# Packed codes kept one tile later, and a shorter rank computation with scatters ahead of the verdict, in a four-layer graph network kernel

**Profile.** How to read it: one execution, slowest core, us unless ns; L and a number is a source line. 1 busy time by engine, 2 the same in 40 slices (tenths; PEclk the granted TensorE clock), 3 DMA queues, 4 the chain that set the end, 5 groups by cost and what they waited for, 6 DMA issues and landing times. The chain is left out here.

```text
span 5836.0 us, 51241 instructions
## 1 busy us (share of the span) xinstructions
PE 2351.9 (40%) x11409; PEld 1558.3 (27%) x11605; DVE 3321.4 (57%) x8620; ACT 2163.0 (37%) x4543; POOL 3550.6 (61%) x3677
## 2 busy tenths in 40 slices
PE   3333434136667762555566546667660000000000
PEld 1111111015555550344444424445440000000000
DVE  4777777557777765787888666666651121212211
ACT  5566555125555552455455334545440000000000
POOL 0000000377777776777777777777777777777776
PEclk7676666558888785667676667888885555555555
DMA  7777777153332324222232242333322222222222
GB/s 308 287 291 287 290 287 285 57 120 79 76 78 76 78 75 99 70 71 73 75 74 71 67 105 76 78 77 79 77 72 57 58 58 59 60 59 60 61 61 55
DMA packets 292751, 646.01 MB, mean 111 GB/s; under 512 B 88818, under 2 KB 214518, under 8 KB 284319
## 3 DMA queue, kind: packets, MB, share of 16 engines
q0 software_dynamic: 120064, 261.12, 18.4%
q1 hardware_dynamic: 126368, 335.60, 16.0%
q10 hardware_dynamic: 46088, 46.68, 2.3%
HBM read 569.26 MB, written 73.85 MB: 110 GB/s over the span
## 5 line engine op out<-in xcount | busy, mean ns | idle before, releaser
L868 POOL DMA_INDIRECT region<-table,region x2217 | 2161.9, 975 | 684.4 <-issue 676.8
L916 POOL DMA_INDIRECT region<-table,region x1073 | 1021.8, 952 | 328.7 <-issue 326.6
L1241 PE MATMUL banks<-region,eq_or_turned 128*128 128x128 f32 x5632 | 962.4, 327 | 336.7 <-ACT eq_or_turned L1103 270.6
L1241 PEld LDWEIGHTS banks<-region,eq_or_turned 128*128 128x128 f32 x5632 | 850.1, 232 | 482.5 <-ACT eq_or_turned L1103 424.0
L1681 DVE TENSOR_REDUCE agg<-region 128x128 f32<-128x2176 f32 (+15 forms) x64 | 265.6, 4150 | 1152.8 <-DMA region<-table,region 1152.8
L844 POOL DMA_INDIRECT sorted_records<-region,rank_u x64 | 62.1, 971 | 1122.2 <-issue 1122.2
L1103 ACT ACTIVATE eq_or_turned<-banks 128x512 f32<-128x512 f32 x704 | 413.9, 593 | 541.1 <-PE banks L1229 537.8
L1531 DVE TENSOR_REDUCE agg<-region 128x128 f32<-128x2176 f32 (+10 forms) x148 | 564.9, 3817 | 0.9
L1143 ACT ACTIVATE region<-row 128x128 f32<-128x128 f32 x64 | 19.8, 309 | 1393.7 <-DMA row<-kept 1393.6
L1229 PE MATMUL banks<-ident,region 128*128 128x128 f32 x2816 | 515.6, 320 | 43.5 <-DVE region L1622 43.4
L1598 DVE CUSTOM_DVE_ANT_0 region<-banks,region 128x512 f32<-128x512 f32 x704 | 480.9, 683 | 63.6 <-ACT region L1074 60.1
(11 more groups left out here) (182 smaller groups left out, 3313.6 us busy)
## 6 DMA issues: line engine op xcount, KB each, us to landing
region<-adj SPq DMA_DIRECT2D x64, 4096.0 KB, 12.6
region<-table,region POOLq DMA_INDIRECT x3290, 2.5
kept<-new ACTq DMA_DIRECT2D x192, 130.0 KB, 2.1
row<-kept SPq DMA_DIRECT2D x192, 130.0 KB, 2.1
codes<-row ACTq DMA_DIRECT2D x64, 256.0 KB, 5.7
region<-table SPq DMA_DIRECT2D x3, 4224.0 KB, 21.2
row<-sorted_records SPq DMA_DIRECT2D x64, 129.0 KB
region<-kept SPq DMA_DIRECT2D x100, 65.0 KB
```

The lines of the kernel that those rows point to most:

```text
L868: nc.gpsimd.indirect_dma_start(gath[x_.g][:, k, :], None, table[x_.l], bass.IndirectOffsetOnAxis(idx_all[:, x_.n, k:k + 1], 0)).then_inc(g ...
L916: nc.gpsimd.indirect_dma_start(gath_last[n % 2][:, k, :], None, table[3], bass.IndirectOffsetOnAxis(idx_all[:, n, k:k + 1], 0)).then_inc(g ...
L1241: last = nc.tensor.matmul(acc_ps, w_eT[:, q % 2, j * P:(j + 1) * P], w_h[:, 4 * c + j, 0:F], start=(c == 0 and j == 0), stop=(c == QUADS - ...
```

**Timings so far.**

- median of 3 runs: 5836.36 us (5835.15 to 5845.24)
- profiled execution, its own time and its span: 5837.85 us, 5836.0 us
- stretch from 200 to 900 us (first stage): busy PE / DVE / ACT / POOL: 281.70 / 513.85 / 416.48 / 0.00 us
- same stretch: granted TensorE clock, DMA share, GB/s: 0.69, 0.74, 287
- first stage ends (last merge on VectorE): about 1070.7 us
- rank and verdict: about 1070.7 to 1106 us
- 64 scatters of the sorted records on POOL: 1107.87 to 1189.2 us
- GpSimd issues of indirect DMAs in the layers (L868, L916): 3183.7 us busy

**Task.**

```python
h = jnp.maximum(_layernorm(x, axis=-1), 0.0)
x = x + elu(softmax(where(adj > 0, leaky_relu(h@W@a1 + (h@W@a2).T), NEG)) @ (h @ W))   # layer 0
h = jnp.maximum(_layernorm(x, axis=-1), 0.0)
x = x + elu(hW + (thresholded, rescaled softmax over neighbours) @ hW)                 # layer 1
h = jnp.maximum(_layernorm(x, axis=-1), 0.0)
x = x + softmax(where(adj > 0, leaky_relu(s_i + s_j.T), NEG)) @ h                      # layer 2
h = jnp.maximum(_layernorm(x, axis=-1), 0.0)
x = x + max(h over the neighbours)                                                     # layer 3
```

**Change tried.** In the first stage `keep_codes` of tile t-1 now stands at the end of ScalarE's work for tile t, behind that tile's `make_mask`, its `rstd`, its ReLU and its copies; the last tile's follows the loop. In the rank computation VectorE no longer copies the totals out of PSUM and no longer subtracts them from the scan: the scan reads PSUM directly, and TensorE's second product uses `before` (`tri` minus 1), waiting for the end of the scan instead of the end of the copy. The 64 scatters are issued by GpSimd once the ranks are there, ahead of its wait for the verdict.

```diff
--- before.py
+++ after.py
@@ -259,6 +259,7 @@
         cls = sb("cls", [P, C])
         limit = sb("limit", [P, C])
         tri = sb("tri", [P, P], BF16)
+        before = sb("before", [P, P], BF16)
         ones_b = sb("ones_b", [P, P], BF16)
         ones_f = sb("ones_f", [P, P])
         ident = sb("ident", [P, P])
@@ -359,9 +360,9 @@
         s_kept = sem("s_kept")
         tab_nat = sems("tab_nat")
         code_kept, code_left = sem("code_kept"), sem("code_left")
-        dv, tot_ps, tot_sb, tri_ps, bad_ps, verdict_done = (
-            sem("dv"), sem("tot_ps"), sem("tot_sb"), sem("tri_ps"), sem("bad_ps"), sem("verdict_done"))
-        sorted_out = sem("sorted_out")
+        dv, tot_ps, scan_done, tri_ps, bad_ps, verdict_done = (
+            sem("dv"), sem("tot_ps"), sem("scan_done"), sem("tri_ps"), sem("bad_ps"), sem("verdict_done"))
+        sorted_out, rank_done, before_set = sem("sorted_out"), sem("rank_done"), sem("before_set")
 
         idx_first, idx_rest, row_in, own_in, g_in = sem("idx_first"), sem("idx_rest"), sems("row_in", 3), sems("own_in", 3), sems("g_in", 3)
         g_last, x_new, sums_read = sems("g_last"), sem("x_new"), sem("sums_read")
@@ -835,14 +836,15 @@
             pool.wait_ge(const_pool, 16)
             for at, v in ((0, -2.0 ** 24), (32, -2.0 ** 22), (64, 2.0 ** 6)):
                 nc.gpsimd.memset(offset_w[at:at + 1, :], v).then_inc(const_pool, 1)
+            pool.wait_ge(recx_in, 16 * T)
+            pool.wait_ge(s_kept, 2 * T)
+            pool.wait_ge(rank_done, 1)
+            for t in range(T):
+                nc.gpsimd.indirect_dma_start(srt, bass.IndirectOffsetOnAxis(rank_u[:, t:t + 1], 0),
+                                             rec[:, t, :], None).then_inc(sorted_out, 16)
             pool.wait_ge(verdict_done, 1)
             v = pool.value_load(verdict[0:1, 0:1], min_val=0, max_val=2 ** 30)
             with pool.If(v < 1):
-                pool.wait_ge(recx_in, 16 * T)
-                pool.wait_ge(s_kept, 2 * T)
-                for t in range(T):
-                    nc.gpsimd.indirect_dma_start(srt, bass.IndirectOffsetOnAxis(rank_u[:, t:t + 1], 0),
-                                                 rec[:, t, :], None).then_inc(sorted_out, 16)
                 for b in range(2):
                     pool.wait_ge(tab_nat[b], 16 * PAIRS)
                 pool.wait_ge(code_left, 16 * T)
@@ -1003,7 +1005,9 @@
                         if b and first > 1:
                             for c in range(2):
                                 keep_list(2 * (i - 2) + c, c)
-                        keep_codes(t, b)
+                        if b or first:
+                            keep_codes(t - 1, 1 - b)
+            keep_codes(T - 1, 1)
             turned(T - 1, 1)
             for c in range(2):
                 rows(T - 2 + c, c, PAIRS - 1)
@@ -1193,9 +1197,10 @@
             for c0, c1 in CT_CHUNKS:
                 last = nc.tensor.matmul(rank_ps[:, c0:c1], ones_b[:], eq[:, c0:c1], start=True, stop=True)
             last.then_inc(tot_ps, 1)
-            pe.wait_ge(tot_sb, 1)
+            pe.wait_ge(scan_done, 1)
+            pe.wait_ge(before_set, 1)
             for c0, c1 in CT_CHUNKS:
-                last = nc.tensor.matmul(rank_ps[:, c0:c1], tri[:], eq[:, c0:c1], start=True, stop=True)
+                last = nc.tensor.matmul(rank_ps[:, c0:c1], before[:], eq[:, c0:c1], start=True, stop=True)
             last.then_inc(tri_ps, 1)
             pe.wait_ge(bad_ps, 1)
             nc.tensor.matmul(hw_ps[0][:, 0:1], ones_f[:], bad_sum[:], start=True, stop=True).then_inc(bad_ps, 1)
@@ -1295,6 +1300,7 @@
             dve.wait_ge(const_dve, C + 1)
             dve.wait_ge(const_pool, 19)
 
+            nc.vector.tensor_scalar(before[:], tri[:], 1.0, None, ALU.subtract).then_inc(before_set, 1)
             for n in range(PLANES):
                 nc.vector.tensor_scalar(plane_w[:, n, :], ident[:], 2.0 ** (n + 10), None, ALU.mult).then_inc(weights_set, 1)
 
@@ -1437,15 +1443,13 @@
                                          cls[:, :, None].broadcast_to([P, C, T]), ALU.is_equal))
             step(nc.vector.memset(ones_ct, 1.0))
             dve.wait_ge(tot_ps, 1)
-            nc.vector.tensor_copy(totals, rank_ps[:, 0:CT]).then_inc(tot_sb, 1)
-            dve.wait_ge(tot_sb, 1)
-            step(nc.vector.tensor_tensor_scan(scan, ones_ct, totals, 0.0, ALU.mult, ALU.add))
-            step(nc.vector.tensor_tensor(scan, scan, totals, ALU.subtract))
+            nc.vector.tensor_tensor_scan(scan, ones_ct, rank_ps[:, 0:CT], 0.0, ALU.mult, ALU.add).then_inc(scan_done, 1)
+            dve.wait_ge(scan_done, 1)
             dve.wait_ge(tri_ps, 1)
             step(nc.vector.tensor_tensor(value, rank_ps[:, 0:CT], scan, ALU.add))
             step(nc.vector.tensor_tensor(value, value, eq, ALU.mult))
             step(nc.vector.tensor_reduce(rank[:], by_class(value).rearrange("p c t -> p t c"), AX_X, ALU.add))
-            step(nc.vector.tensor_copy(rank_u[:], rank[:]))
+            nc.vector.tensor_copy(rank_u[:], rank[:]).then_inc(rank_done, 1)
 
 
             step(nc.vector.tensor_tensor(by_class(totals), by_class(value),
```

**After the run.** New time over old: 0.9778, so faster.

| | before | after |
|---|---|---|
| median | 5836.82 us | 5708.97 us (5707.16 to 5710.32, 4 runs) |
| ratio to before, 95% interval | | 0.9778, 0.9761 to 0.9795 |
| span of the profiled execution | 5836.0 us | 5708.6 us |
| 200 to 900 us: busy DVE / ACT | 513.85 / 416.48 us | 582.04 / 481.13 us |
| same stretch: DMA share, GB/s | 0.74, 287 | 0.85, 328 |

The change made the kernel 128 us faster, 2.2%. The span shrank by 127.4 us, and 119.6 of it lie ahead of the end of the first stage.

The account below looks back on a forecast made before the run. ScalarE and TensorE taking turns were held to bound the first stage, GpSimd's issues the layers. Savings of 93 us (first stage), 3 us (ranking) and 9 us (scatters) made 105 us less: 5731 us, between 5700 and 5770.

Parts of the forecast that it names:

- What bounded the first stage before: First stage: ScalarE and TensorE taking turns set 32.3 us a pair; VectorE, waiting 6.4 us a pair for x, did not.
- VectorE's own work as the next limit: First stage: VectorE's own work in a pair of tiles is 32.3 - 6.4 = 25.9 us.
- The new wait: First stage: VectorE idles about 3.3 us a pair until ScalarE has copied the odd tile's codes; new period 29.2 us.
- The number of pairs: First stage: 3.1 us less in each of some 30 pairs, 93 us in all.
- Ranks and scatters: Ranking: two VectorE passes go, a product comes, 3 us less; scatters start right behind the ranks, 9 us less.
- The layers: Layers behind 1190 us: paced by GpSimd's issues, they should only shift in time.
- The way to slower: First stage: x wait stays 6.4 us, new 3.3 us adds: 35.6 us a pair, 5923 us; slower given chance 0.04.

**Why the direction and most of the chain were right, and the gain larger than predicted.**

The prediction was 105 us less, 5731 us; it was 128 us less, 5709 us.

**The main cause.** Before, ScalarE and TensorE took turns on every tile: mask, packing, copy of the packed codes, next mask, with ScalarE idle for 4.6 us a tile while TensorE packed. With the copy one tile later ScalarE no longer waits for the packing: the even tile's runs under the odd tile's mask, and the odd tile's beside ScalarE's small operations, with its copy only behind the next mask. The pair of tiles fell from 32.3 to 28.26 us, and the stage ended 119.6 us earlier. With this move alone and the ranks untouched the kernel took 116.2 us less than before (5726.4 against 5842.6 us), so it is the cause of nine tenths of the gain. What stops it at 28.26 us is VectorE: with the copy moved once more, so that VectorE no longer waits for it, a pair took 26.71 us.

**What bounded the first stage before: mostly right, told too simply.** The prediction held that the turns set the pace and that VectorE's 6.4 us a pair of waiting for x was not the limit. With x queued ahead of the adjacency load in the old kernel that wait vanished, VectorE waited 5.1 us a pair for ScalarE instead, and the pair fell only to 30.7 us (43.3 us less in all). So of the 4.0 us that the change saved, at most 1.6 could be had from earlier x; the rest needs the turns to be broken. As the traces of one pair each show it, the late x did count because TensorE cannot reuse a PSUM bank before VectorE has searched it once, and a late VectorE was late there: in the old trace the packing of an even tile started at 605.24, right behind that search pass, 2.8 us after the mask had ended. The timeline of the kernel before:

```profile
595.25 7.12 ACT L945 ACTIVATE region<-region,quarter 128x8192 bf16<-128x8192 int32 x1 [1.09 <-issue]
...
605.24 0.59 PE L1169 MATMUL banks<-ones_b,offset_w 128*128 128x512 bf16 x1 [11.64 <-DVE left_or_z L1315]
...
612.80 7.12 ACT L945 ACTIVATE region<-region,quarter 128x8192 bf16<-128x8192 int32 x1 [0.73 <-ACT row L960]
```

With x first the packing of an even tile started at 610.66, behind a mask that ended at 610.32. The DMA row of the old kernel gives the x load 12.7 us from issue to landing for 64 KB, as long as the 4 MB ahead of it (12.6 us); queued ahead of it x took 8.8 us. The Trainium skill, page "DMA: Bandwidth & Descriptors", section "Queues, rings and completion order", says that each DMA engine consumes a ring's descriptors in order; these rows agree.

**VectorE's own work as the next limit: right.** It was worked out as 32.3 - 6.4 = 25.9 us; after the change a pair of 28.26 us holds 2.36 us of waiting, which leaves 25.90.

**The new wait: right in kind, mis-sized.** VectorE was to idle 3.3 us a pair until ScalarE had copied the odd tile's codes, for a pair of 29.2 us. This is the term that failed: it is 2.36 us, for 28.26. From where the search could begin to where VectorE resumes it is 3.1 us (619.79 to 622.85), not 3.3, as the copy starts without a gap behind the last small copy (622.03, which that copy's end at 622.13 overlaps). And of these, 0.70 us are not idle: the first search pass of the even tile, whose codes have been copied long before, runs in them. The prediction, and the description of the kernel ahead of it, let the whole search of a pair wait for both copies; in the code each tile's first pass waits for its own tile's (`code_kept` at `2 * i + b + 1`), so only the odd tile's waits. Together that is 0.9 us a pair, 28 us over 30 pairs, and more than the whole difference of 23 us. The wait as such was shown by moving the copy once more, right behind the mask and ahead of the operations that wait for the statistics: the wait disappeared, the pair took 26.71 us, and the kernel 168.0 us less than before instead of 128.

**The number of pairs: right by luck.** The prediction took the saving of a pair times some 30. 4.04 us times 30 is 121, against the 119.6 us measured, but the gain is spread otherwise. The first six tiles gained 15.4 us, the next 28 pairs 28 x 4.04 = 113, and the end gave back 9: the mask of the last tile but one starts 128.4 us earlier (889.59 against 1018.01), the last merge ends only 119.6 us earlier. What makes the start gain more and the end less was not followed up.

**Ranks and scatters: 12 us predicted, 10.6 measured in the traces** (from the last merge to the first gather). Two passes less and a product more were 3.3 us (3 predicted), and the scatters start 8.9 us earlier against the ranks (9 predicted). Not foreseen: the first scatter meets a VectorE pass and takes 2.80 us instead of 1.17, 1.6 us more. With the ranks and scatters changed alone the kernel took 9.7 us less, 2 to 13 by its interval, so the split of these 10.6 us rests on the traces.

**The layers: right that they only shift, but for 3 us.** From the first gather to the end it was 4641.4 us and is 4644.2. GpSimd's gather issues in them are 2.4 us busy longer (3186.1 against 3183.7), which was left open.

**The way to slower** (x stays late by 6.4 us and the new wait adds to it) did not come: once the turns were broken, VectorE had no wait for x left between 100 and 920 us. Each adjacency load starts when a mask ends, and with the pace set by VectorE the masks end earlier against its program than they did. In one pair the adjacency load ahead of the even tile's x was issued at 602.71 before, 8.2 us ahead of VectorE's being ready for that x (610.93); after, at 614.72, 15.3 us ahead (630.05).

In sum, against the 105 us that were forecast: 26.6 us more from the first stage (119.6 against 93), 1.4 less from the ranks, 2.8 less in the layers, so 22.4 us more, and 127.4 in the span.

**What to carry to other kernels.**

When two engines take turns through a pair of buffers and neither is near full, put the consumer's copy one step later in its program: the work of the two can then overlap. Look for the new period at the other engines too; here it lay at a third one, as its own work plus the wait that the new order created. Place the moved copy ahead of anything that waits for that third engine: here that order alone was worth another 1.5 us a pair. When such a handoff is priced, follow every semaphore tile by tile, since part of the waiting engine's work is often released earlier.

**What the runs showed of the hardware.**

The first indirect scatter took 2.80 us when it started 1.05 us into a VectorE comparison of two SBUF operands (975.01 to 977.83), and ended 1.03 us behind it, close to one undisturbed scatter of 0.97 us. This repeated in all three kernels with early scatters (2.80, 2.80, 2.81 us), while it was 1.17 us in those with the scatters behind the verdict. The next VectorE pass, a reduction with one SBUF operand (977.86 to 980.68), left the scatter at 979.17 at 0.97 us. Nor did a pass with its second operand in PSUM hold up a gather of the kernel before (its timeline in the first layer):

```profile
1238.89 2.80 DVE L1525 TENSOR_TENSOR region<-region,banks 128x2560 f32<-128x2560 f32 x1
1238.96 0.95 POOL L868 DMA_INDIRECT region<-table,region  x1 [0.30 <-issue]
```

The Trainium skill, page "SBUF — State Buffer", section "SBUF: two separate sides", describes the port pair that VectorE and GpSimd share as an exclusive lock, taken by a VectorE operation with two SBUF inputs against a GpSimd operation that reads SBUF; these rows agree with it. It cost 1.6 us once. No run here took the pass away, so the lock as the reason rests on these rows.
